# Scan passes: who makes the inputs of the fourth, seventh and eighth pair, and when

**Trace summary.** One profiled execution on the slowest core, in us unless ns is written; L12 is line 12 of the kernel. 1 busy time (PEld: TensorE's weight loads), 2 busy tenths in 40 slices (PEclk: granted clock), 3 DMA queues, 4 the chain that ended last, 5 costly groups with the idle time before them and its releaser, 6 DMA issues. The chain is left out here.

```text
span 608.2 us, 6835 instructions; the slowest of 8 cores (598.1 to 608.2 us)
## 1 busy us (share of the span) xinstructions
PE 372.5 (61%) x1568; PEld 216.0 (36%) x1568; DVE 472.3 (78%) x1235; ACT 302.0 (50%) x679; POOL 275.6 (45%) x166
## 2 busy tenths in 40 slices
PE   7399795795976078786868877787957220000323
PEld 3166453374444043543435443435433120000111
DVE  5489797287581778989798989989797669998565
ACT  1488784243235668586957687686853220000021
POOL 3402700610140197987979697879796200001000
PEclk9689799598796579789987899898978755555555
DMA  4893000000000615234250908072330000000000
GB/s 109 221 265 101 3 2 2 0 1 1 0 1 1 207 72 171 108 98 182 71 209 3 276 1 277 2 174 105 126 153 1 1 9 2 9 8 5 0 1 9
DMA packets 24589, 45.42 MB, mean 75 GB/s; under 512 B 8039, under 2 KB 14308, under 8 KB 24420
## 3 DMA queue, kind: packets, MB, share of 16 engines
q1 hardware_dynamic: 22724, 43.84, 23.1%
q10 hardware_dynamic: 1824, 1.14, 0.9%
HBM read 42.49 MB, written 0.39 MB: 71 GB/s over the span
## 5 line engine op out<-in xcount | busy, mean ns | idle before, releaser
L1652 POOL TENSOR_TENSOR m_read<-m_state,m_c_rep 128x1024 f32<-128x1024 f32 x62 | 145.0, 2352 | 11.5 <-DVE bank L1633 4.7
L1537 PE MATMUL bank<-m_read,ident 128*128 128x512 f32 x256 | 127.0, 645 | 25.1 <-POOL m_read L1652 25.1
L1570 ACT ACTIVATE bank<-bank,w_a 128x256 f32<-128x256 f32 (+1 forms) x256 | 101.5, 455 | 31.6 <-DVE bank L1872 13.5
L1595 POOL TENSOR_TENSOR m_inp<-m_u_kept,m_b_rep 128x1024 f32<-128x1024 f32 x32 | 75.0, 2346 | 52.3 <-ACT m_u_kept L1556 47.4
L1622 DVE TENSOR_TENSOR_SCAN m_state<-bank,m_state,m_inp 128x256 f32<-128x256 f32 x128 | 85.1, 729 | 8.8 <-ACT bank L1570 7.7
L1613 DVE TENSOR_TENSOR_SCAN m_state<-bank,m_inp 128x512 f32<-128x512 f32 x64 | 74.6, 1207 | 16.1 <-ACT bank L1570 15.8
L1537 PEld LDWEIGHTS bank<-m_read,ident 128*128 128x128 f32 x256 | 51.9, 207 | 84.9 <-issue 51.4
L568 ACT ACTIVATE s_prob<-bank,s_shift 128x512 f32<-128x512 f32 x64 | 43.9, 689 | 13.2 <-DVE s_shift L490 10.4
L483 DVE TENSOR_REDUCE s_top<-bank 128x1 f32<-128x512 f32 x64 | 43.8, 685 | 6.1 <-PE bank L431 6.1
L2253 PE MATMUL bank<-db_follow,db_below 77*77 77x512 f16 x2 | 1.3, 636 | 72.1 <-DVE db_follow L2196 70.1
L1595 DVE TENSOR_TENSOR m_inp<-bank,m_b_rep 128x1024 f32<-128x1024 f32 x32 | 38.3, 1218 | 1.5 <-DMA m_b_rep<-m_rows 0.2
(11 more groups left out here) (440 smaller groups left out, 756.8 us busy)
## 6 DMA issues: line engine op xcount, KB each, us to landing
m_b_rep<-m_rows SPq DMA_DIRECT2D x32, 512.0 KB, 7.8
m_c_rep<-m_rows SPq DMA_DIRECT2D x32, 512.0 KB, 10.3
w_taps<-in_mb_conv SPq DMA_DIRECT2D x1, 2048.0 KB
w_in_w<-in_mb_in SPq DMA_DIRECT2D x1, 1024.0 KB
s_k<-kparts SPq DMA_DIRECT2D x6, 128.0 KB, 2.6
w_out_w<-in_mb_out SPq DMA_DIRECT2D x1, 512.0 KB
s_q<-qparts SPq DMA_DIRECT2D x3, 128.0 KB, 2.4
s_q<-qparts ACTq DMA_DIRECT2D x3, 128.0 KB, 3.8
```

Of the source, the lines that this page charges most:

```text
L1537: done = pe.matmul(self.chip.bank[:, SUM, :], self.chip.ident[:], m.read[:, q % READS, n % PAIR].rearrange("p c t -> p (c t)"), start=(n = ...
L1570: last = a.activation(self.half(DECAY + at % DECAYS, c)[:, first:], step_of(m, k)[:, c, first:], ACT.Exp, scale=m.w.a[:, k // CHUNKS, c, n ...
L1595: return eng.tensor_tensor(lanes(m.inp[:, q % INPUTS]), u.unsqueeze(1).broadcast_to([P, PAIR, NCH, CH]), over_channels(m.b_rep, p), ALU.mult)
L1652: return eng.tensor_tensor(m.read[:, q % READS], lanes(m.state[:, p]), over_channels(m.c_rep, p), ALU.mult)
```

**Timings so far.**

| | us |
|---|---|
| time, median of 3 runs (608.65 to 609.8) | 608.73 |
| profiled execution, its own time | 609.98 |
| profiled execution, span of the slowest core (core 7) | 608.2 |
| spans of the eight cores | 598.1 to 608.2 |
| VectorE busy over the span | 472.3 (78%) |
| TensorE busy | 372.5 (61%) |
| ScalarE busy | 302.0 (50%) |
| GpSimd busy | 275.6 (45%) |
| stage of the loop from 341.7 to 372.7 us: length | 31.00 |
| in it, VectorE, GpSimd, TensorE, ScalarE busy | 27.48, 27.84, 24.84, 24.39 |
| one input, 128x1024: on VectorE, on GpSimd (mean) | 1.218, 2.346 |
| one read, 128x1024, on GpSimd (mean) | 2.352 |
| one unit's scan: in one piece, in two halves (mean) | 1.207, 2 x 0.729 |

**Task.**

```python
def _mamba_block(h, in_w, cw, cb, xp_w, dtp_w, dtp_b, A_log, Dp, out_w):
    xz = jnp.einsum('bld,ed->ble', h, in_w)
    x, z = jnp.split(xz, 2, axis=-1)                       # 256 channels each
    x = jax.nn.silu(causal_conv4(x, cw) + cb)
    x_dbl = jnp.einsum('bld,ed->ble', x, xp_w)
    dt = jax.nn.softplus(jnp.einsum('blr,dr->bld', x_dbl[..., :64], dtp_w) + dtp_b)
    Bc = x_dbl[..., 64:80]
    Cc = x_dbl[..., 80:]
    A = -jnp.exp(A_log)
    def step(hstate, inp):                                 # over 512 tokens, 16 states
        dt_i, B_i, C_i, x_i = inp
        dA = jnp.exp(dt_i[..., None] * A)
        hstate = dA * hstate + (dt_i * x_i)[..., None] * B_i[:, None, :]
        return hstate, jnp.einsum('bdn,bn->bd', hstate, C_i)
    ...
    y = (ys + Dp * x) * jax.nn.silu(z)
    return jnp.einsum('ble,de->bld', y, out_w)
```

**Patch.** The input of the fourth pair goes from VectorE to GpSimd, where it stands ahead of the first read; that of the eighth pair goes from GpSimd to VectorE. VectorE makes those of the seventh and eighth pair together behind the scan of unit 7, no longer that of the seventh ahead of the scan of unit 6. Either engine still makes four inputs in a pass.

```diff
-POOL_MADE = (2, 4, 5, 7)
+POOL_MADE = (2, 3, 4, 5)
 VECTOR_MADE = tuple(p for p in range(PAIRS) if p not in POOL_MADE)
...
 VECTOR_ORDER = (
-    ("input", 0), ("scan", 0), ("scan", 1), ("join", 0), ("input", 1), ("input", 3), ("scan", 2), ("stats", 0),
-    ("scan", 3), ("root", 0), ("scan", 4), ("scan", 5), ("input", 6), ("scan", 6), ("scan", 7), ("scan", 8), ("scan", 9), ("scan", 10), ("scan", 11), ("scan", 12), ("scan", 13), ("scan", 14), ("scan", 15),
-    ("soft", 0), ("soft", 1), ("soft", 2), ("soft", 3), ("u", 0))
+    ("input", 0), ("scan", 0), ("scan", 1), ("join", 0), ("input", 1), ("scan", 2), ("stats", 0), ("scan", 3), ("root", 0),
+    ("scan", 4), ("scan", 5), ("scan", 6), ("scan", 7), ("input", 6), ("input", 7), ("scan", 8), ("scan", 9), ("scan", 10),
+    ("scan", 11), ("scan", 12), ("scan", 13), ("scan", 14), ("scan", 15), ("soft", 0), ("soft", 1), ("soft", 2), ("soft", 3),
+    ("u", 0))
 POOL_ORDER = (
-    ("input", 2), ("read", 0), ("input", 4), ("input", 5), ("read", 1), ("read", 2), ("read", 3), ("read", 4),
-    ("input", 7), ("read", 5), ("read", 6), ("read", 7))
+    ("input", 2), ("input", 3), ("read", 0), ("input", 4), ("input", 5), ("read", 1), ("read", 2), ("read", 3), ("read", 4),
+    ("read", 5), ("read", 6), ("read", 7))
```

**Predicted.** Two engines' fixed orders were taken to bound each stage: VectorE up to the middle, then the front's chain from turn to softplus. Seven stages at 0.75 us gave 5.3 us, the last pass nothing: 614.0 us, range 608.5 to 619.0.

**Outcome.** The edit cost 1.9% of the run time.

The change makes the kernel slower: 621.13 us (median of 4 runs, 620.38 to 622.13) against 609.26 us, a ratio of 1.0188 with a 95% interval of 1.0172 to 1.0204, that is 11.9 us. For the experiments the kernel before was run again, 25 times, with a median of 609.9 us; a few executions in which one half of the chip is slower (2 of those 25, and one of the kernel before with only the read late) are left out of the ratios.

What follows compares the result with a forecast made beforehand.

Steps and rivals of the forecast that it cites:

- The chain: In the stage shown, GpSimd's first read 2.3 us late delays sums, turn (1.6 us), scans 6 and 7, gate, z.
- The link from z to the stage's end: Behind z, tables, rank and softplus follow 1.3 us late; VectorE's waits take up the rest; 0.75 us a stage.
- the length of the sums after the late read: On TensorE ahead of the turn, sums starting near 350.8 take 2.55 us; 2.3 us more idle may cost some clock.
- The sorting of stages by their slack: Stages differ in slack before the turn: with about 2 us, -0.2 to 0.2 us; in the first, with none, about 2.
- The first stage: The stage with no slack before the turn, forecast at about 2 us.
- The last pass: The final pass, which has no front beside it, forecast at nothing.
- The strongest way to the other side: Turn's delay hides in slack, scans 6 and 7 run 2.4 us sooner, giving 601 us; chance of faster 0.14.
- The gate's wait for two inputs: Front's gate waits for both VectorE inputs behind scan 7, going from 357.35 to 360.9; z near 361.9, not 360.56.

**Why the prediction had the right chain and too small a size.**

The main cause: GpSimd's first read of a stage, put behind a second input, starts 2.3 us late, and TensorE, which adds that read up (the sums) before it may turn, that is transpose, the front of the next pass, stands idle meanwhile and then does the sums at its lower clock. So the turn comes about 2 us late on the mean of the stages, and the scans of units 6 and 7, the front's gate matmuls and ScalarE's step z behind them follow. With the read alone moved back, the changed kernel took 603.8 us, not 621.1; with the read alone made late in the kernel before, it took 617.4 us, not 609.9; with the read late and TensorE's idle time filled with extra matmuls, so that the clock stayed up, it took 609.3 us. So of the 17.3 us between the first two, 11.8 are the clock's and 5.5 are left with the read late at the higher clock. Below, even stages are the four with the scans of passes 0, 2, 4 and 6, odd ones the three with 1, 3 and 5.

- **Forecast slower, 614.0 us with a range of 608.5 to 619.0; measured 621.13 us.** The direction held, but the time lies above the range: 11.9 us of loss where 5.3 from 608.7 were forecast.
- **The chain (late read, late sums, late turn, decay of unit 6, scans 6 and 7, both inputs, gate, z) held link by link, as far as z.** In the stage of pass 4, z starts 7.7 us behind the start of the turn (369.10 against 361.41 us); the forecast had 7.6. Moving that one read alone, in either kernel, bears it out. The link from z to the stage's end was priced too low: 5.3 us were spread over seven stages, 0.75 us each, as waits of VectorE were to take up the rest. In fact z came 2.47 (even) and 1.66 us (odd) later, and the stages got 2.36 and 1.29 us longer.
- **The step that failed is the length of the sums after the late read.** The forecast took the 2.55 us that they had in one stage of the kernel before, where they followed the projection at once and the granted clock was 0.75. It noted that longer idle time might cost clock, but gave that no time in the sum. In the changed kernel TensorE is idle for up to 3.2 us ahead of them, the clock granted over them in the stage of pass 4 is 0.52, and they take 3.72 us on the mean of the even stages and 3.52 of the odd ones; before, both means were 2.85, and in a stage at full clock 1.98. The turn came at 12.0 to 13.2 us into the stage in the place of the 11.2 forecast. The kernel that filled the idle time settles it: with four extra matmuls a stage that compute nothing needed, the sums took 1.9 to 2.4 us in every stage that had them, and the time fell from 621.1 to 609.3 us.
- **The Trainium skill (TensorE: Matmul & The Clock Gate, Part 1: The HAM clock gate) says the same of the clock:** the array gets half or all of its 2.4 GHz pulses, by how busy TensorE has recently been. By that rule, idle time put ahead of matmuls has a second price in their own length. The trace agrees: 0.50 granted in the idle stretch, 0.52 over the sums, 1.00 behind them (stage of pass 4); with the stretch filled, 0.91 over the fillers and 1.00 over the sums (stage of pass 5).
- **The sorting of stages by their slack failed with it.** For stages with about 2 us of slack ahead of the turn the forecast was -0.2 to 0.2 us, as the read's 2.3 us nearly fits in. The odd stages, to which the one read that way belongs, grew by 1.29 us each, since the turn moved by 1.9 us on their mean. Their slack was 1.98 us only where the sums had run at the higher clock; its mean was 0.8 us. The even ones grew by 2.36 us. The first stage, forecast at about 2 us, grew by 1.86 (33.43 to 35.28 us, means of the eight cores), but not as forecast, and so partly by luck: before, the first read was late there on several cores already, so it moved by 0.9 us and the turn by 1.25 us on the mean. z, which moved by 1.86 us, now starts right behind the gate, and the gate moved by 3.2 us.
- **The last pass was forecast at nothing; it gave back 1.7 us.** From the last copy of `u` to the end the cores took 166.8 us before and 165.1 after, on the mean. GpSimd no longer makes an input between its last reads (on core 7 at 460.79 us before). There TensorE stood idle for 2.62 us and then took 7.11 us, at a granted clock of 0.76, for the last twelve records of the sums; in the changed kernel these took 5.74 us at 1.00 after 0.31 us of idle time (its wait, of 2.49 us, comes earlier, with sixteen records at 0.83 behind it). The place of the first read has no part in it: with it put back the stretch took 165.3 us, and with it alone late in the kernel before 167.1. No run parts the two engines' new orders here fully; with the seventh pair's input alone put back it took 166.0 us.
- **The strongest way to the other side was sound where its condition held.** It said that if the turn's delay hid in slack the stages would end about 1 us earlier and the kernel take 601 us. With the read ahead of the second input, and all else as changed, the turn was on time, the stages ended 0.2 (even) and 1.3 us (odd) earlier, the last pass 1.5 us, and the kernel took 603.8 us. The change lost because of the place of one read, not because of what moved on VectorE.
- **The gate's wait for two inputs** cost more than I gave it once the turn was late: with the seventh pair's input made in VectorE's idle time ahead of scan 6 the kernel took 615.3 us, where I had expected 616.5 at best from this chain alone. z came 1.0 us (even) and 0.6 us (odd) sooner; with the turn's own shift taken out, about 0.7 us is the gate's in either kind. In the even stages the turn came 0.3 us sooner (12.63 to 12.35 us), as the sums took 3.47 us and not 3.72, at a clock somewhat less low; why the clock differed, no run shows.

These parts don't add up one by one: the read alone costs 7.5 us in the old order, and the rest of the change gains 6.1 us with an early read but costs 3.7 us more (621.1 against 617.4) with a late one.

**What to carry to other kernels.**

When a producer moves later, follow who stands idle for it: if that is TensorE, price the wait with the matmuls behind it at the low clock (here sums that take 1.9 us at the higher clock took 3.7), not with the length that they happen to have in one stage. A clock that was low before as well may have cost nothing because slack stood behind it: see whether the change uses up that slack. In engines with fixed orders, look for the step that a whole front hangs on (here the turn, behind the sums of the first read), and keep what feeds it first in its producer's order; whatever has slack goes behind it. Then check one swap alone: moving a single read back turned a loss of 11.9 us into a gain of 6.

**What the runs showed of the hardware that I had not expected.**

In the stage of pass 4 four fp32 matmul records of 512 columns took 3.65 us after 3.16 us of idle TensorE, and 1.98 us with 1.89 us of useless matmuls and 1.53 us of idle time ahead of them. So extra work on an engine that waits shortened a stage: TensorE did eight records more in it, and the kernel took 11.8 us less than without them.

The idle time directly ahead doesn't tell the clock by itself. In the changed kernel's stage of pass 3 on core 0 the sums took 3.78 us at 0.50 after only 1.59 us of idle time, as long as the 1.53 us after which they ran at 1.00 with the fillers. There TensorE had waited for 3.22 us ahead of the projection, and the clock was at 0.50 over the projection already.
